# A bias row added by GpSimd instead of by a product on TensorE, in a two-layer graph network

**Profile.** The page is one execution under the profiler, slowest core; times in us unless marked ns, Lnnn a source line. Parts: engine busy times, 40 slices in busy tenths (PEclk is TensorE's granted clock), DMA queues, the critical chain, the costliest instruction groups (busy, mean ns, idle before and its releaser), DMA issues.

```text
span 2438.1 us, 38139 instructions
## 1 busy us (share of the span) xinstructions
PE 2337.7 (96%) x11383; PEld 1468.8 (60%) x11383; DVE 1951.4 (80%) x7317; ACT 1616.5 (66%) x3092; POOL 1389.1 (57%) x1380
## 2 busy tenths in 40 slices
PE   3899999999999999999999999999996999999997
PEld 2566666666666666666666666666663555555554
DVE  6888888889889889889888888888865577667663
ACT  3778778877877877877877787777862333434332
POOL 5555555554554554544544545545425787888886
PEclk8999999999999999999999999999998999999999
DMA  5555655665665664655555555555334444444442
GB/s 151 133 150 151 157 154 146 161 157 141 163 164 130 166 167 124 172 161 128 167 160 135 160 161 143 156 157 150 112 116 125 143 129 137 136 132 139 128 135 64
DMA packets 185563, 351.10 MB, mean 144 GB/s; under 512 B 37834, under 2 KB 90968, under 8 KB 185359
## 3 DMA queue, kind: packets, MB, share of 16 engines
q1 hardware_dynamic: 131150, 245.61, 31.6%
q0 software_dynamic: 51744, 101.48, 20.1%
q10 hardware_dynamic: 2464, 1.58, 0.2%
HBM read 220.85 MB, written 129.25 MB: 144 GB/s over the span
## 4 chain that ended last, share of the span: by engine, by line
PE 85%; POOL 7%; issue 3%; DVE 2%; ACT 1%; DMA 1%; POOLq 0%; SPq 0%; ACTq 0%; DVEq 0%
PE psD L357 25%; PE psV L332 16%; PE psU L332 16%; PE psT L327 8%; PE psD L350 5%; PE psD L332 4%; POOL out L935 3%; POOL room L931 3%; PE psU L327 2%; PE psV L357 2%; PE psV L453 2%; PE psU L345 2%; PE psV L454 2%; POOL room L1006 1%; PE psV L452 1%
## 5 line engine op out<-in xcount | busy, mean ns | idle before, releaser
L537 ACT ACTIVATE room<-room,an_shift,an_rstd 128x128 f32<-128x128 f32 x1568 | 622.7, 483 | 11.3 <-DVE an_shift L696 11.3
L677 DVE BATCH_NORM_STATS2 an_stats<-room 128x6 f32<-128x128 f32 x2352 | 481.6, 277 | 8.9 <-DMA room<-x 5.6
L941 POOL DMA_DIRECT2D room<-x x98 | 94.7, 966 | 550.3 <-DVE room L712 550.3
L357 PE MATMUL psD<-W2bs,room 128*128 128x128 f32 x3136 | 402.1, 281 | 0.0
L357 PEld LDWEIGHTS psD<-W2bs,room 128*128 128x128 f32 x3136 | 364.8, 191 | 44.4 <-issue 44.4
L327 PEld LDWEIGHTS psT<-ident,room 128*128 128x128 f32 x1960 | 226.9, 142 | 182.1 <-issue 140.6
L327 PE MATMUL psT<-ident,room 128*128 128x128 f32 x1960 | 259.7, 276 | 47.2 <-ACT room L537 27.4
L527 ACT ACTIVATE room<-psT 128x1024 f32<-128x1024 f32 (+1 forms) x294 | 251.1, 872 | 11.7 <-PE psT L327 11.7
L935 POOL DMA_INDIRECT out<-room,rowidx x196 | 205.8, 1050 | 58.0 <-issue 52.3
L931 POOL DMA_INDIRECT room<-x_scratch,src_row x196 | 197.5, 1008 | 70.5 <-issue 67.8
L357 PE MATMUL psD<-upd_W2s,room 128*128 128x128 f32 x1568 | 228.8, 289 | 0.0
(11 more groups left out here) (118 smaller groups left out, 3837.2 us busy)
## 6 DMA issues: line engine op xcount, KB each, us to landing
room<-x SPq DMA_DIRECT2D x98, 512.0 KB
room<-x POOLq DMA_DIRECT2D x98, 512.0 KB, 5.6
x_scratch<-room SPq DMA_DIRECT2D x98, 512.0 KB, 4.8
out<-room SPq DMA_DIRECT2D x98, 512.0 KB
a_room<-edge_attr_T SPq DMA_DIRECT2D x49, 256.0 KB, 3.2
a_same<-same_scratch SPq DMA_DIRECT2D x49, 256.0 KB, 3.4
x_scratch<-a_room SPq DMA_DIRECT2D x49, 256.0 KB, 7.8
room<-x_scratch SPq DMA_DIRECT2D x49, 256.0 KB, 3.9
```

What stands on the lines that cost most here:

```text
L357: last = pe.matmul(tile(ps, j), tile(part, j), weights[:, h, :], start=False, stop=(h == len(parts) - 1 and j == first + TILES - 1))
L537: last = act.activation(tile(dst, j), tile(src, j), func, bias=an.shift[r][:, c:c + 1], scale=an.rstd[r][:, c:c + 1])
L677: last = dve.bn_stats(norms.stats[b % 2][:, first + j, :], tile(src, j))
L941: pool.dma_start(dst, src, accum_op=ALU.add).then_inc(semaphore, 16)
```

**Starting point.**

| what | value |
|---|---|
| time, median of 3 runs | 2440.93 us (2438.82 to 2441.47) |
| profiled execution: its time, its span | 2440.02 us, 2438.1 us |
| busy over the span: TensorE, VectorE, ScalarE, GpSimd | 96%, 80%, 66%, 57% |
| granted TensorE clock, mean | 0.989 |
| two steps in mid-phase (L696 at 1001.64 us, again two steps on at 1037.90 us) | 36.26 us |
| VectorE's idle stretches in these two steps | 1.18, 1.02 and 2.06 us |
| L350, products of three rows, into psD and psV | 392 and 49, 386 and 385 ns mean |
| L696, VectorE on 128x36, in the first phase | 196 ns mean |
| L958, GpSimd's addition of 128x512, in the first phase | 1267 ns mean |

**Computes.**

```python
h = maximum(_layernorm(x), 0)
# first layer, with h as its x
msg_in = concatenate([h[src], h[dst], edge_attr], -1)
messages = relu(msg_in @ msg_W1 + msg_b1) @ msg_W2 + msg_b2
aggregated = segment_sum(messages, dst, n_nodes)
u = relu(concatenate([h, aggregated], -1) @ upd_W1 + upd_b1)
updated = u @ upd_W2 + upd_b2
x = x + _layer_norm(h + updated, ln_gamma, ln_beta)
# second layer, for a node without edges
h = maximum(_layernorm(x), 0)
out = x + relu(concatenate([h, agg, glob], -1) @ W2a + b2a) @ W2b + b2b
```

**Patch.** The bias `upd_b2` is no longer a product. GpSimd adds its row, broadcast over tiles, in place to the normalised rows (`n_xn`, `a_xdn`) once TensorE has transposed them; VectorE's adds of L829 and L843 wait for that too. The output bias keeps its product. VectorE does the affine of an edge group ahead of the output add instead of behind it. The splitting of the bias into three parts handles one row instead of two and moves from step -2 to step 0.

```diff
@@ TensorE
-                    biased_rows_product(psV, UPD_B2, [a_uT], upd_W2s, 0).then_inc(A["o_ps"], 1)
+                    rows_product(psV, [a_uT], upd_W2s, 0, TILES).then_inc(A["o_ps"], 1)
...
-                    for half_ in range(2):
-                        last = biased_rows_product(psD, UPD_B2, [n_uT[p % 2]], upd_W2s, TILES * half_)
-                    last.then_inc(N["d_ps"], 1)
+                    rows_product(psD, [n_uT[p % 2]], upd_W2s, 0, PAIR_TILES).then_inc(N["d_ps"], 1)
@@ VectorE
                     affine(p, T, PAIR_TILES, n_t[p % 2], n_x1[p % 4], N["z"], 2 * (p + 1), N["zb"])
+                e = k - 2
+                if even and edge(e):
+                    dve.wait_ge(S["norms"], 2 * e + 3 + 3)
+                    if edge(e - 2):
+                        dve.wait_ge(a_stored[e % 2], landed(e - 2, 2))
+                    affine(2 * e + 3, ET, TILES, a_t, a_new[e % 2], A["z"], e + 1, A["zb"])
                 p = s - 4
                 if pair(p):
...
-                e = k - 2
-                if even and edge(e):
-                    dve.wait_ge(S["norms"], 2 * e + 3 + 3)
-                    if edge(e - 2):
-                        dve.wait_ge(a_stored[e % 2], landed(e - 2, 2))
-                    affine(2 * e + 3, ET, TILES, a_t, a_new[e % 2], A["z"], e + 1, A["zb"])
...
                     dve.wait_ge(N["d_ps"], p + 1)
+                    dve.wait_ge(N["hb"], p + 1)
                     dve.tensor_tensor(n_t[p % 2][:, :], n_xn[p % 2][:, :], psD[:, :], ALU.add).then_inc(N["t"], 1)
...
                     dve.wait_ge(A["o_ps"], e + 1)
+                    dve.wait_ge(A["hb"], e + 1)
                     dve.tensor_tensor(a_t[:, :], a_xdn[e % 2][:, :], psV_lo, ALU.add).then_inc(A["t"], 1)
@@ GpSimd
+            def add_row(t, row, n):
+
+                return pool.tensor_tensor(tiles(t), tiles(t), row.unsqueeze(1).broadcast_to([P, n, P]), ALU.add)
+
...
                     pool.tensor_tensor(a_new[e % 2][:, :], a_new[e % 2][:, :], a_xd[e % 4][:, :], ALU.add
                                        ).then_inc(A["new"], 1)
+                p = s + 1
+                if pair(p):
+                    if p == 0:
+                        pool.wait_ge(free_in, 16)
+                    pool.wait_ge(N["hT_ps"], p + 1)
+                    add_row(n_xn[p % 2], upd_b2_b, PAIR_TILES).then_inc(N["hb"], 1)
+                e = k
+                if not even and edge(e):
+                    pool.wait_ge(A["sd_ps"], e + 1)
+                    add_row(a_xdn[e % 2], upd_b2_b, TILES).then_inc(A["hb"], 1)
```

More of the change, by code:

```diff
@@ L62, in build @@
         one = sb("one", [1, 1])
-        free_b = sb("free_b", [P, 3, P])
-        gamma_b, beta_b, b2b_b = (free_b[:, k, :] for k in range(3))
+        free_b = sb("free_b", [P, 4, P])
+        gamma_b, beta_b, b2b_b, upd_b2_b = (free_b[:, k, :] for k in range(4))
         msg_W1s = sb("msg_W1s", [P, 3, P])
@@ L77, in build @@
         ones3 = sb("ones3", [3, P], BF16)
[L78 to L81, removed]
+        bias_rest = sb("bias_rest", [1, 3, P])
+        bias_parts = sb("bias_parts", [1, 3, GROUP], BF16)
+        bias_rows = sb("bias_rows", [3, GROUP], BF16)
         msg_W2T = sb("msg_W2T", [P, P])
@@ L168, in build @@
         S = sems("batch", "stats link var sd norms")
-        N = sems("n", "xn hT_ps hT u_ps uT d_ps t z zb x1n h1T_ps h1T v0_ps v1_ps v0T v1T o_ps out")
+        N = sems("n", "xn hb hT_ps hT u_ps uT d_ps t z zb x1n h1T_ps h1T v0_ps v1_ps v0T v1T o_ps out")
         n_x_in, n_x1_in, n_x1_stored = (slot_sems(f"n_{w}", 4) for w in ("x_in", "x1_in", "x1_stored"))
         n_out_stored = slot_sems("n_out_stored", 2)
-        A = sems("a", "xsn xdn sd_ps sdT m_ps mT sum u_ps uT o_ps t z zb new")
+        A = sems("a", "hb xsn xdn sd_ps sdT m_ps mT sum u_ps uT o_ps t z zb new")
         a_xs_in, a_attr_in, a_stored = (slot_sems(f"a_{w}", 2) for w in ("xs_in", "attr_in", "stored"))
@@ L230, in _ @@
             load_x(0)
-            sp.dma_start(bias_rest[:, 0, :, :], free_rows[2:4, :].rearrange("(o k) f -> o k f", o=1)).then_inc(bias_in, 16)
             sp.dma_start(nextc[:, :, :], next_cols).then_inc(next_in, 16)
@@ L235, in _ @@
             sp.dma_start(prevr, prev_rows).then_inc(rows_in, 16)
+            sp.dma_start(bias_rest[:, 0, :], free_rows[2:3, :]).then_inc(bias_in, 16)
             for s in range(FIRST, END):
@@ L253, in _ @@
                     sp.wait_ge(L["counts_out"], 32)
-                if s == -2:
-                    sp.wait_ge(bias_chain, 8)
+                if s == 1:
+                    sp.wait_ge(bias_chain, 5)
                     for r in range(3):
-                        sp.dma_start(bias_rows[r:r + 1, :, :], bias_parts[:, r, :, :]).then_inc(bias_rows_in, 16)
+                        sp.dma_start(bias_rows[r:r + 1, :], bias_parts[:, r, :]).then_inc(bias_rows_in, 16)
                 if s == 2:
@@ L347, in rows_product, with biased_rows_product @@
                 return last
[L349 to L354, removed]
+            def biased_rows_product(ps, parts, weights, first):
+                pe.matmul(ps[:, first * P:(first + TILES) * P], ones3[:, :], bias_rows[:, :], start=True, stop=False)
                 for j in range(first, first + TILES):
@@ L415, in _ @@
                 if pair(p):
+                    if p == 0:
+                        pe.wait_ge(bias_rows_in, 48)
                     pe.wait_ge(N["v0T"], p + 1)
@@ L422, in _ @@
                     for half_ in range(2):
-                        biased_rows_product(psD, B2B, [n_v0T[p % 2], n_v1T[p % 2]], W2bs, TILES * half_).then_inc(N["o_ps"], 1)
+                        biased_rows_product(psD, [n_v0T[p % 2], n_v1T[p % 2]], W2bs, TILES * half_).then_inc(N["o_ps"], 1)
                 p = s + 1
@@ L460, in _ @@
                         pe.wait_ge(N["out"], p - 4 + 1)
-                    if p == 0:
-                        pe.wait_ge(bias_rows_in, 48)
-                    for half_ in range(2):
-                        last = biased_rows_product(psD, UPD_B2, [n_uT[p % 2]], upd_W2s, TILES * half_)
-                    last.then_inc(N["d_ps"], 1)
+                    rows_product(psD, [n_uT[p % 2]], upd_W2s, 0, PAIR_TILES).then_inc(N["d_ps"], 1)
                 if s == -1:
@@ L550, in _ @@
             weights(W2bs, W2b, last_w_in)
-            act.dma_start(free_b[:, :, :], free_rows[0:3, :].rearrange("(o k) f -> o k f", o=1).broadcast_to([P, 3, P])
+            act.dma_start(free_b[:, :, :], free_rows.rearrange("(o k) f -> o k f", o=1).broadcast_to([P, 4, P])
                           ).then_inc(free_in, 16)
@@ L770, in bias_split @@
                 for part in range(3):
[L771 to L774, removed]
+                    dve.tensor_copy(tiles(bias_parts[:, part, :]), bias_rest[:, part, :].unsqueeze(1).broadcast_to([1, TILES, P])
+                                    ).then_inc(bias_chain, 1)
                     if part < 2:
-                        dve.wait_ge(bias_chain, 3 * part + 2)
-                        dve.tensor_tensor(bias_rest[:, part + 1, :, :], bias_rest[:, part, :, :], bias_parts[:, part, :, 0:P],
+                        dve.wait_ge(bias_chain, 2 * part + 1)
+                        dve.tensor_tensor(bias_rest[:, part + 1, :], bias_rest[:, part, :], bias_parts[:, part, 0:P],
                                           ALU.subtract).then_inc(bias_chain, 1)
-                        dve.wait_ge(bias_chain, 3 * part + 3)
+                        dve.wait_ge(bias_chain, 2 * part + 2)
             for r in range(2):
@@ L842, in _ @@
                     dve.wait_ge(A["o_ps"], e + 1)
+                    dve.wait_ge(A["hb"], e + 1)
                     dve.tensor_tensor(a_t[:, :], a_xdn[e % 2][:, :], psV_lo, ALU.add).then_inc(A["t"], 1)
                 if s == -2:
-                    bias_split()
                     lists_first()
@@ L875, in _ @@
                     lists_third()
+                if s == 0:
+                    bias_split()
             d_ps = psU[:, GROUP:PAIR]
```

**Forecast.** It took VectorE to set the pace once TensorE is relieved: 34.7 us per 2 steps plus 2.2 us lost is 36.9, 49 times 0.6 us or 30 us more than before; 2470 us, between 2370 and 2530 us.

**After the run.** The edit cost 3.4% of the run time.

The changed kernel takes 2524.24 us (median, 2514.82 to 2526.83), the kernel before 2439.93 us (2438.82 to 2441.47): a ratio of 1.0338, 95% interval 1.0309 to 1.0367, or 84 us more. The profiled execution took 2521.9 us, its span is 2520.0 us.

A forecast was written before the change was run, and what follows sets the result against it.

The forecast's parts named there:

- TensorE bounds the first phase: First phase of the kernel before: TensorE hardly pauses in 2 steps of 36.3 us, and VectorE waits for it.
- five fewer products of three rows: First phase, TensorE: five products of three rows are removed per 2 steps, relieving it of 2.0 to 2.5 us.
- 34.7 us without a collision: First phase: time of 2 steps with VectorE setting the pace and nothing held up, giving 2363 us in all.
- 4.3 us of VectorE's idle time: First phase: VectorE's idle time in the 36.3 us of 2 steps, of which about 2 us stay.
- the additions begin when the transposes end: Odd steps: GpSimd's addition starts just when VectorE begins its variances, five small instructions, which wait out nearly all of 2.5 us.
- statistics and adds out of PSUM are free of this: VectorE's statistics of one operand and adds out of PSUM were taken as not held up by GpSimd's additions.
- the size of the loss in two steps, 2.2 us: Odd steps: VectorE's small variance instructions lose 2.2 us per 2 steps waiting for GpSimd's addition of 2.5 us for a pair.
- a "perhaps": Odd steps: the variances would perhaps also wait out the edge group's addition behind the pair's, 1.27 us long.
- the 36.3 us that I took for two steps: First phase of the kernel before: length taken for 2 steps, against which the changed kernel's 36.9 us were set.

**Why the prediction was right in its direction and wrong in its size.**

The main cause of the loss: VectorE's small instructions with two SBUF operands (the variances) stand still while GpSimd adds the bias. With the additions left out the kernel took 2370.75 us, with all of them begun right behind the affine 2371.46 us, and as changed 2524.24 us. So the moment of the additions costs 153 us, against the 69 us that the rest of the change brings (2439.93 to 2370.75).

- That TensorE bounds the first phase, and that five fewer products of three rows relieve it, held. Without the additions, and with VectorE's order of before, the kernel took 2340.38 us: 99 us less from the products and the lighter splitting of the bias. Two steps fell from 36.09 to 34.16 us, by 1.93 us, a little below the 2.0 to 2.5 us of the forecast.
- That two steps would take 34.7 us without a collision was met: 34.81 us without the additions, 34.88 us with them placed clear of the variances. It was partly luck. The terms as the prediction states them (36.3 us, less 4.3 us of VectorE's idle time, of which 2 us stay) add up to 34.0 us, not 34.7; what stayed of that idle time, ahead of the same three instructions, was 130 us in all or some 2.7 us in two steps. Nor did VectorE alone set the pace, which the prediction had it do: without the additions TensorE was still busy for 97% of mid-phase. The affine of the edge group ahead of the output add has its share in that: put back, without additions, the time fell from 2371 to 2340 us.
- That the additions begin when the transposes end, and in every second step meet the variances, held: the pair's addition began at 1004.08 us and the subtraction beside it at 1004.22 us. It took 2.28 us instead of 0.22. In the kernel before, such variances began 0.57 us ahead of the transposes' end (1035.34 and 1035.91 us); only in the changed kernel do they begin behind it, by 0.23 us.
- That statistics and adds out of PSUM are free of this held: 1.64 us for eight statistics and 0.69 us for the add of the edge group, with an addition beside them as without.
- The step that failed is the size of the loss in two steps, 2.2 us: it counted the pair's addition and left the edge group's out of the sum, as a "perhaps". VectorE got through one small instruction for each addition, and the second addition held the next: 1.30 us instead of 0.21. Together 3.15 us are lost in two steps; over the phase the two small groups grew by 152 us. With the edge group's addition alone left out, the second one took its 0.21 us again and the kernel 2492.59 us: 32 us less, and not 54, as VectorE then waited some 24 us longer for slower products of TensorE.
- So two steps took 37.81 us, not 36.9. That is 44 us over 97 steps; about 10 us more come from the 36.3 us that I took for two steps of the kernel before, where the mean is 36.09 us. Together they are the 54 us by which 2470 us fell short.

The page of the Trainium skill, SBUF — State Buffer, says in its section Who interferes with whom that a VectorE instruction with two SBUF inputs contends for an exclusive lock with a GpSimd instruction that reads SBUF, while a VectorE instruction with at most one SBUF input, outside its 2-port modes, does not. The trace agrees on both: 2.28 us for the small subtraction with two SBUF operands, to the end of GpSimd's addition, and 0.69 us for the add with an operand in PSUM.

**What to carry to other kernels.**

That GpSimd has idle time does not make work given to it free: look on the timeline at what VectorE does in the very microseconds in which that work will run, and put it beside VectorE's instructions of one SBUF operand or with an operand in PSUM. Such a loss shows as no wait; it sits in the duration of small instructions, so compare mean durations of groups of one shape between two traces. A semaphore that says when work may begin also fixes what it collides with: the same additions, begun some 10 us later, cost nothing.

**What the runs showed of the hardware that I had not expected.**

It seems to go the other way too. In the changed kernel a gather of GpSimd, issued while VectorE ran its affines (instructions with two SBUF operands in a row, from 1011.31 to 1017.80 us), took 3.63 us (1013.81 us in the timeline) where its neighbours behind the affines take 0.94 to 0.95 us; the gather ahead of it, beside the same affines, took 1.05 us. Between 100 and 1700 us of that trace every one of GpSimd's indirect transfers that took over 1.3 us (126 of 674) ran beside affines; as many others beside affines took less, and what tells these apart the traces don't show. The mean of the gathers of destination rows rose from 982 to 1403 ns. It cost no time: with the additions right behind the affine, single gathers are as long (3.64 us at most), and the kernel is as fast as without additions. The page SBUF — State Buffer of the Trainium skill tells, in its section SBUF: two separate sides, of GpSimd's descriptors held back by VectorE's 2-port modes. Here the instructions beside the long gather are SCALAR_TENSOR_TENSOR with two SBUF operands, and no run shows whether they run in such a mode.

The clock fell in one update product and not in another behind idle times of TensorE of much the same length: 0.54 granted behind 2.06 us of idle time, 1.00 behind 2.13 us, in one execution of the kernel without the edge groups' addition. What else tells them apart these runs don't show.
